# Making the low half of a transposed context in the keys-and-values stage instead of the recurrence stage

## What was changed

In the recurrence stage Pool makes the low part for batch 0 alone. For batches 1 to 3 the context is loaded a second time in the stage of keys and values, one batch ahead, into four new tiles, and Pool makes the low part there. The keys of batch `b` wait for all four chunks of that batch. Pool's loops in both stages and SyncE's loops are unrolled. Core of the diff:

```diff
 # stage_wkv
-                with sp.Fori(1, B) as b:
+                for b in range(1, B):
                     for c in range(KC):
-                        sp.wait_ge(v_split, b * KC + c + 1)
+                        if b == 1:
+                            sp.wait_ge(v_split, c + 1)
+                        sp.wait_ge(hi_ready, (b - 1) * KC + c + 1)
                         sp.wait_ge(v_copied, b * KC + c + 1)
                         load_v(b, c)
...
                 def split(b, c):
-                    n = b * KC + c
-                    pool.wait_ge(hi_ready, n + 1)
-                    pool.tensor_tensor(ctxT_lo[:, c, bass.ds(b * S, S)], v[c][:, :],
-                                       ctxT_hi[:, c, bass.ds(b * S, S)], ALU.subtract).then_inc(v_split, 1)
-
-                turns(pool, (times_v, 1), (values, 3), (split, 1))
+                    if b == 0:
+                        pool.wait_ge(hi_ready, c + 1)
+                        pool.tensor_tensor(ctxT_lo[:, c, 0:S], v[c][:, :], ctxT_hi[:, c, 0:S], ALU.subtract
+                                           ).then_inc(v_split, 1)
+
+                turns(pool, (times_v, 1), (values, 3), (split, 1), unrolled=True)
 # stage_kv
+        ctx = [m.sb(f"ctx{c}", [P, S], F32) for c in range(KC)]
...
+                def load_context(b):
+                    for c in range(KC):
+                        if b > 1:
+                            sp.wait_ge(ctx_split, KC * (b - 1) + c + 1)
+                        sp.dma_start(ctx[c][:, :], ctx_t[b, c * P:(c + 1) * P, :]).then_inc(ctx_loaded[c], 16)
...
+                load_context(1)
                 pieces(0)
-                with sp.Fori(1, B) as i:
+                for i in range(1, B):
+                    if i + 1 < B:
+                        load_context(i + 1)
                     pieces(i)
                     store_v(i - 1)
...
                 def keys(b, g):
                     n = NKV * b + g
+                    pe.wait_ge(ctx_split, KC * b + KC)
                     pe.wait_ge(kf_ready, n + 1)
...
+                pool.sem_inc(ctx_split, KC)
...
+                def context_low(b, c):
+                    if b + 1 < B:
+                        at = slice((b + 1) * S, (b + 2) * S)
+                        pool.wait_ge(ctx_loaded[c], 16 * (b + 1))
+                        pool.tensor_tensor(ctxT[1][:, c, at], ctx[c][:, :], ctxT[0][:, c, at], ALU.subtract
+                                           ).then_inc(ctx_split, 1)
+
-                turns(pool, (square_parts, 0), (key_low, 2))
+                turns(pool, (square_parts, 0), (context_low, 0), (key_low, 2), unrolled=True)
```

More of the change, by code:

```diff
@@ L201, in stage_wkv, with turns @@
         x_added = m.sem("x_added")
-        def turns(eng, *steps):
+        def turns(eng, *steps, unrolled=False):
             def batch(b):
@@ L212, in turns @@
             batch(0)
-            with eng.Fori(1, B) as b:
-                batch(b)
+            if unrolled:
+                for b in range(1, B):
+                    batch(b)
+            else:
+                with eng.Fori(1, B) as b:
+                    batch(b)
             batch(B)
@@ L326, in _ @@
                 act.preload_act_table_set("natural_log_exp_and_others")
-                act.sem_inc(v_split, KC)
                 act.sem_inc(v_copied, KC)
@@ L1261, in _, with stage_kv @@
                     dve.bn_stats(stats[:, t, :], X[:, t, :]).then_inc(stats_ready, 1)
-def stage_kv(nc, ctxT, KT, v_parts, ff, w, bk_cols, bv_rows, kn_w, slot_rows, w_ff, ff_part):
+def stage_kv(nc, ctxT, ctx_t, KT, v_parts, ff, w, bk_cols, bv_rows, kn_w, slot_rows, w_ff, ff_part):
     W_PIECE = w_ff.shape[1] // NT
@@ L1282, in stage_kv @@
         eps = m.sb("eps", [P, 1], F32)
+        ctx = [m.sb(f"ctx{c}", [P, S], F32) for c in range(KC)]
+        ctx_loaded = [m.sem(f"ctx_loaded{c}") for c in range(KC)]
+        ctx_split = m.sem("ctx_split")
         ones = m.sb("ones", [P, P], BF16)
@@ L1351, in pieces @@
                         t = TPB * i + j
-                        if isinstance(i, int):
+                        if i == 0:
                             sp.wait_ge(w_split, j + 1)
@@ L1356, in pieces @@
                         sp.dma_start(ff[j][:, :], w_ff[:, bass.ds(t * W_PIECE, W_PIECE)]).then_inc(ff_loaded[j], 16)
-                    if isinstance(i, int):
+                    if i == 0:
                         sp.wait_ge(zeros_made, 1)
-                    for j in range(1 if isinstance(i, int) else 0, Z_STEP):
+                    for j in range(1 if i == 0 else 0, Z_STEP):
                         sp.dma_start(slot_rows[bass.ds((Z_STEP * i + j - 1) * Z_ROWS, Z_ROWS), :]
@@ L2380, in build @@
                     stage_wkv(nc, X, ctxT, ident, time_row, x, ctx_t, wu_cols, w_row, ff, w_kv)
-                stage_kv(nc, ctxT, KT, v_parts, ff, w_kv_parts, bk_cols, bv_rows, kn_w, slot_rows, w_ff, ff_part)
+                stage_kv(nc, ctxT, ctx_t, KT, v_parts, ff, w_kv_parts, bk_cols, bv_rows, kn_w, slot_rows, w_ff, ff_part)
             with ExitStack() as moe:
```

## What the kernel has to compute

```python
# 4 batches of 512 tokens, 512 channels
x = x + _wkv(w, u, _layernorm(x), ctx_2048)          # recurrence along the tokens
...
k = (ctx_2048 @ Wk + bk).reshape(b, se, NKV, HD)     # 4 heads of 128
v = (ctx_2048 @ Wv + bv).reshape(b, se, NKV, HD)
k = _rmsnorm(k, kn_w)
```

## The kernel as it stood

| | |
|---|---|
| median of 3 runs | 1838.59 us (1835.06 to 1839.79) |
| the profiled execution's own time | 1838.83 us |
| span of its trace | 1837.2 us |
| granted TensorE clock, mean of the span | 0.881 of full speed |
| busy: PE, VectorE (DVE), ScalarE (ACT), Pool | 81%, 74%, 58%, 44% |

### Its profile

How to read it: one execution, slowest core, us unless ns; L and a number is a source line. 1 busy time by engine, 2 the same in 40 slices (tenths; PEclk the granted TensorE clock), 3 DMA queues, 4 the chain that set the end, 5 groups by cost and what they waited for, 6 DMA issues and landing times. The chain is left out here.

```text
span 1837.2 us, 35647 instructions
## 1 busy us (share of the span) xinstructions
PE 1486.7 (81%) x9974; PEld 875.3 (48%) x9974; DVE 1356.6 (74%) x2341; ACT 1066.1 (58%) x1917; POOL 805.5 (44%) x637
## 2 busy tenths in 40 slices
PE   4768955799599999704899999999999998806766
PEld 2433435344477777502455555555555555403322
DVE  6996765788477777574488778877877777476698
ACT  3545655222355555304677777777777777344685
POOL 3773657610355555465655336534643543012000
PEclk9558965899799999955999999999999999957988
DMA  4107930642577777452265555555554555310111
GB/s 166 35 29 253 330 121 0 235 143 74 212 283 283 284 288 285 159 165 75 55 133 120 102 102 125 120 104 103 121 126 97 103 104 108 70 46 0 45 47 46
DMA packets 336618, 243.21 MB, mean 132 GB/s; under 512 B 277553, under 2 KB 289841, under 8 KB 330930
## 3 DMA queue, kind: packets, MB, share of 16 engines
q1 hardware_dynamic: 317394, 152.41, 32.7%
q0 software_dynamic: 10736, 73.93, 10.6%
q10 hardware_dynamic: 8432, 16.25, 2.3%
HBM read 121.96 MB, written 53.48 MB: 95 GB/s over the span
## 5 line engine op out<-in xcount | busy, mean ns | idle before, releaser
L1817 ACT ACTIVATE att_prob<-att_s,att_low 128x512 f32<-128x512 f32 x256 | 184.3, 720 | 166.6 <-DVE att_low L1882 165.8
L1891 DVE SCALAR_TENSOR_TENSOR att_p<-att_prob,att_inv,att_p 128x512 bf16<-128x512 f32 x256 | 230.2, 899 | 5.7 <-ACT att_p L1824 1.8
L1882 DVE CUSTOM_DVE_ANT_0 att_s<-att_bank_s,att_nmask 128x512 f32<-128x512 f32 x256 | 175.6, 686 | 58.0 <-PE att_bank_s L1720 55.7
L1734 PE MATMUL att_bank_o<-att_pT,att_V_hi 128*128 128x128 bf16 x2048 | 200.8, 220 | 2.5 <-DMA att_pT<-att_p 2.5
L1734 PEld LDWEIGHTS att_bank_o<-att_pT,att_V_hi 128*128 (+1 forms) x2048 | 168.7, 98 | 62.8 <-DMA att_pT<-att_p 3.9
L1971 POOL TENSOR_TENSOR att_q_lo<-att_qf,att_q_hi 128x512 bf16<-128x512 f32 x64 | 74.6, 1165 | 255.9 <-ACT att_q_hi L1811 255.8
L1734 PE MATMUL att_bank_o<-att_pT,att_V_lo 128*128 128x128 bf16 x1024 | 186.5, 220 | 0.0
L1824 ACT ACTIVATE att_p<-att_prob,att_inv 128x512 bf16<-128x512 f32 x256 | 181.0, 707 | 0.4 <-DVE att_inv L1887 0.4
L1214 POOL TENSOR_TENSOR routed_w_lo<-routed_w_f,routed_w_hi 128x2048 bf16<-128x2048 f32 x31 | 126.3, 4075 | 20.8 <-ACT routed_w_hi L1076 20.1
L1157 DVE TENSOR_TENSOR routed_hid_lo<-routed_hid,routed_hid_hi 128x256 bf16<-128x256 f32 x62 | 99.5, 1604 | 29.3 <-ACT routed_hid_hi L1098 28.7
L1699 PE MATMUL att_bank_q<-xnT_hi,att_wq_hi 128*128 (+1 forms) x256 | 99.0, 387 | 18.3 <-POOL att_wq_lo L2008 18.2
(11 more groups left out here) (314 smaller groups left out, 4282.9 us busy)
## 6 DMA issues: line engine op xcount, KB each, us to landing
slot_rows<-kv_zeros SPq DMA_DIRECT2D x31, 512.0 KB, 6.1
routed_xr<-slot_rows SPq DMA_DIRECT2D x31, 512.0 KB, 3.9
slot_out<-routed_y ACTq DMA_DIRECT2D x31, 512.0 KB, 2.8
ff<-w_ff SPq DMA_DIRECT2D x16, 512.0 KB, 4.7
shared_ff<-w_ff SPq DMA_DIRECT2D x32, 256.0 KB, 3.9
X<-x SPq DMA_DIRECT2D x4, 1024.0 KB, 9.1
wkv_v<-ctx_t SPq DMA_DIRECT2D x16, 256.0 KB, 2.6
w_ff<-shared_ff SPq DMA_DIRECT2D x32, 128.0 KB, 1.7
```

The costliest lines, as they stand in the source:

```text
L1734: ins = pe.matmul(bank_o[h % 2][:, i * P:(i + 1) * P], V[a][:, it % 2 * TPB + k, :], pT[N % SLOTS_P][:, c * TPB + k, :], start=(k == 0 and ...
L1817: act.activation(prob[N % SLOTS_P][:, :], s[N % SLOTS_S][:, :], ACT.Exp, scale=-1.0, bias=low[:, N:N + 1], accum_out=total[:, N:N + 1]).th ...
L1882: dve.tensor_tensor_reduce(s[N % SLOTS_S][:, :], bank_s[N % 2][:, :], nmask[:, N % TPB, :], 1.0, 3.0e38, ALU.add, ALU.min, low[:, N:N + 1] ...
L1891: dve.scalar_tensor_tensor(p[N % SLOTS_P][:, 1, :], prob[N % SLOTS_P][:, :], inv[:, N:N + 1], p[N % SLOTS_P][:, 0, :], ALU.mult, ALU.subtr ...
```

## Measured

The kernel now needs 0.57% more time.

The changed kernel takes 1847.55 us (median of 6 runs, 1845.81 to 1849.58); the kernel before 1837.46 us (median of 6 runs, 1835.06 to 1839.79). The ratio is 1.0057, with a 95% interval of 1.0045 to 1.0069: slower by about 10 us. The profiled execution has a span of 1845.8 us, where before had 1837.2.

A forecast was written before the change was run, and what follows sets the result against it. TensorE was taken to bound the stage of keys and values; about 12 us saved in the recurrence stage against 11 us of stalls gave about -1 us, no change that can be told: 1837.5 us, range 1829 to 1845.

The forecast's parts named there:

- Recurrence stage, 11 to 12.5 us saved: Recurrence stage: twelve of sixteen splits leave, giving back 0.9 to 1.05 us a step, 11 to 12.5 us in all.
- A stall of 3.2 to 3.7 us at each of three edges: Stage of keys and values: keys wait for Pool's last low-part chunk at each batch edge, 10 to 11 us in all.
- the 1.0 to 1.6 us allowed for: Batch edges: Pool's time to make the last low-part chunk behind the squares of the batch's last step.
- Nothing behind the stall: Stage of keys and values: TensorE taken as busy 30.00 of 30.00 us at full clock; no cost listed after a stall.
- The added transfers are hidden: The 3 MB loaded again come beside transfers at a DMA share of 0.84 and were taken as hidden.
- longer turns of Pool and VectorE: Other waits from longer turns between Pool and VectorE may add 0 to 3 us.
- The strongest way to slower: Batch edges: Pool's extra operation delays VectorE's normalising, ScalarE evacuates later, stalls 5 to 6 us, near 1845 us; slower 0.21.

## Afterwards

### Why the prediction was wrong

The main cause of the outcome is the wait of TensorE at the three batch edges of the stage of keys and values, where the first keys of batches 1, 2 and 3 wait for Pool's last chunk of the low part, together with the half clock that follows each wait: 12.9 + 6.2 us against 10.4 us won in the recurrence stage. With the same Pool work and the same loads, but the last chunk made a step earlier, the kernel took 1829.64 us (0.9949 of before), and the stage was as short as before the change, 94.07 against 94.13 us.

- *Recurrence stage, 11 to 12.5 us saved by taking `split` out of the turns of Pool and VectorE.* The mechanism was right, the size slightly high. The step went from 7.10 to 6.20 us, the low end of the forecast of 0.9 to 1.05 us, and the next stage began 10.4 us earlier. No run unrolls Pool's loops alone; but the 0.90 us that a step lost is what VectorE's numerator lost of its busy time, 1.64 to 0.74 us, once `split` no longer stood beside it.
- *A stall of 3.2 to 3.7 us at each of three edges, 10 to 11 us.* The mechanism was right and the size too small: the keys began 3.91, 4.93 and 4.09 us behind the place where they belonged (one spacing of 0.216 us behind the matmul ahead of them), 12.9 us. At the first edge the added operation took 1.56 us of the 1.0 to 1.6 us allowed for, and the matmul began 0.23 us behind its end, for which the sum had no term. At the second Pool was done with the squares only 3.14 us behind that place; in the kernel before it was 2.29 us there, and 2.13 us at the first edge, which the forecast multiplied by three.
- *Nothing behind the stall.* This is the step that failed. The sum counted a stall as the idle time alone and took full clock (30 of 30 us busy at 1.00 before) for granted behind it. Behind each wait there was a stretch at a clock of 0.50 with TensorE busy all the time, and 38 matmuls took 14.4 us in place of 8.2 us: 6.2 us that were no term of the sum. That it is the wait that brings them, and not the Pool work or the transfers, is shown by the kernel before with a bare wait added at each of the same three edges: it took 1859.82 us (1.0116), with the clock at 0.50 behind the waits.
- *The added transfers are hidden, and longer turns of Pool and VectorE cost 0 to 3 us.* Right: with the last chunk made a step early, all of this work and all of the transfers together cost nothing that can be seen in the stage (94.07 against 94.13 us).
- *The strongest way to slower: ScalarE evacuates later and each edge stalls 5 to 6 us, 1845 us.* The time came out near that, but not on that way. At the first edge ScalarE's evacuation (its reading of the finished keys out of TensorE's bank) began 1.35 us ahead of the place where the next keys belonged, just as before the change; at the second it was 0.68 us ahead, where it had been 1.19, so that 0.5 us of that edge's extra microsecond may have come this way, and no more. No edge stalled for more than 4.93 us.

From the 1837.5 us measured for the kernel before, the same sum with the measured terms gives 1837.5 - 10.4 + 12.9 + 6.2 = 1846.2 us; 0.95 us more of half clock at the start of the stage, which the change is not shown to cause, and 0.3 us at its end bring it to 1847.4, beside 1847.55 measured. Without the half clock behind the waits the same sum gives 1841 us, inside the range.

### What to carry to other kernels

Work that is moved to an engine with time to spare must also be done in time: ask of the last piece which wait it ends, and place it a step ahead of its reader. In a stage where TensorE is busy without a break, price a stall of several microseconds as its idle time and the matmuls behind it at half clock; here that came to half as much again.

### What the runs showed of the hardware that was not expected

Behind waits of 1.28 and 2.44 us the granted clock stayed at 1.00; behind one of 2.67 us and behind all nine waits of 3.75 to 5.04 us at the batch edges of three kernels it fell to 0.50, and stayed there for some 3.4 to 5.9 us of unbroken work. No limit is read from these few cases: the waits of 2.44 and 2.67 us are only 0.23 us apart, and no run shows that their length made the difference. Nor does the clock fall at one point of a wait: in the changed kernel it was still 1.00 when TensorE went on after 3.75 us, and fell some 0.7 us later; in the wait of 4.77 us it had fallen before TensorE went on.

In the recurrence stage of the changed kernel's trace the clock kept at 1.00 to about 109 us, while in that of the kernel before it fell to 0.50 at about 46 us. This difference is not the change's doing, and little of the 10.4 us comes from it: in the traces of two kernels that have the recurrence stage of before, the one with only the second stage changed and the one with only the bare wait added, the clock kept at 1.00 through 140 us, and their first keys began at 148.26 and 148.13 us, beside 148.45 us in the kernel before. With half clock through most of that stage it was thus longer by no more than some 0.3 us.
